# One maximum per bank of scores instead of one per pair of banks, in the second cross attention

## The edit

`scores` signals after each bank (two heads) instead of after both, and waits ahead of each bank for the maximum of that bank of the step before. `maxima` has two reductions, each 128x512 from one bank, with a wait and a signal of its own, in place of one of 128x1024. The counts in `turn_max` double.

```diff
             def turn_max(i, st, hf):
-                pe.wait_ge(sig("max4_ready"), nth(i, st, G2, 4 * hf + 4))
+                pe.wait_ge(sig("max4_ready"), nth(i, st, 2 * G2, 8 * hf + 8))
...
-                need(pe, "max4_ready", nth(i, st, G2, u))
                 for hh in range(4):
+                    if hh % 2 == 0:
+                        need(pe, "max4_ready", nth(i, st, 2 * G2, 2 * u - 1 + hh // 2))
                     for c in range(2):
                         last = nc.tensor.matmul(psum[64 * c:64 * c + 64, 2 + hh // 2, (hh % 2) * S:(hh % 2 + 1) * S],
                                                 Q4[:, st % 4, 4 * u + hh, 64 * c:64 * c + 64], KM4[:, st % 4, c, u, :], start=True, stop=True)
-                last.then_inc(sig("s4_ready"), 1)
+                    if hh % 2:
+                        last.then_inc(sig("s4_ready"), 1)
...
             def maxima(i, st, u):
-                dve.wait_ge(sig("s4_ready"), nth(i, st, G2, u + 1))
-                src = psum[:, 2:4, :].rearrange("p a (h k) -> p (a h) k", h=2)
-                nc.vector.tensor_reduce(max4[:, st % 2, 4 * u:4 * u + 4], src, AX.X, ALU.max, negate=True).then_inc(sig("max4_ready"), 1)
+                for n in range(2):
+                    dve.wait_ge(sig("s4_ready"), nth(i, st, 2 * G2, 2 * u + n + 1))
+                    src = psum[:, 2 + n, :].rearrange("p (h k) -> p h k", h=2)
+                    nc.vector.tensor_reduce(max4[:, st % 2, 4 * u + 2 * n:4 * u + 2 * n + 2], src, AX.X, ALU.max,
+                                            negate=True).then_inc(sig("max4_ready"), 1)
```

## The computation

```python
q = X @ Wq.T + bq                     # X is the layer norm of x
k = encoder_output @ Wk.T + bk
v = encoder_output @ Wv.T + bv
scores = einsum('bgrqd,bgkd->bgrqk', q, k) / sqrt(16)
scores = where(mask, -inf, scores)
out = einsum('bgrqk,bgkd->bgrqd', softmax(scores), v)
x = x + tanh(g) * (out @ Wo.T + bo)
```

## Baseline

| | us |
|---|---|
| median of 3 runs (3639.6 to 3641.79) | 3640.35 |
| the profiled execution's own time | 3640.45 |
| its span in the trace | 3638.7 |
| TensorE busy | 2964.6 |
| VectorE busy | 2587.6 |
| ScalarE busy | 1659.0 |
| the 128 instructions of `maxima` (1013.7 to 1438.2 us) | 156.0 |

### Profiler output for the unedited kernel

The page is one execution under the profiler, slowest core; times in us unless marked ns, Lnnn a source line. Parts: engine busy times, 40 slices in busy tenths (PEclk is TensorE's granted clock), DMA queues, the critical chain, the costliest instruction groups (busy, mean ns, idle before and its releaser), DMA issues.

```text
span 3638.7 us, 50394 instructions
## 1 busy us (share of the span) xinstructions
PE 2964.6 (81%) x18610; PEld 1737.3 (48%) x18610; DVE 2587.6 (71%) x4515; ACT 1659.0 (46%) x2581; POOL 853.8 (23%) x1293
## 2 busy tenths in 40 slices
PE   3899899883778888388888643899999999998998
PEld 1333466662344444166666521444444444444565
DVE  4799769999756565688888735677777777776433
ACT  3000044444335555048788853444444444455343
POOL 2444200000000000025666661222222222221000
PEclk8899999996889999699999866999999999999999
DMA  7222112121201010300000003000000000002000
GB/s 260 83 85 70 33 56 65 60 63 53 62 22 24 23 24 10 124 1 1 1 1 1 1 20 121 7 6 1 6 7 1 6 7 1 7 28 68 12 17 17
DMA packets 52642, 132.51 MB, mean 36 GB/s; under 512 B 6416, under 2 KB 19536, under 8 KB 51152
## 3 DMA queue, kind: packets, MB, share of 16 engines
q1 hardware_dynamic: 43216, 96.11, 8.6%
q10 hardware_dynamic: 9216, 33.56, 3.0%
HBM read 119.03 MB, written 4.19 MB: 34 GB/s over the span
## 4 chain that ended last, share of the span: by engine, by line
PE 37%; DVE 17%; issue 10%; ACT 7%; POOL 1%; DMA 1%; SPq 0%; DVEq 0%; ACTq 0%; POOLq 0%
PE psum L1091 11%; PE psum L1890 4%; PE psum L2349 3%; PE psum L2390 3%; ACT area_g L1963 3%; PE psum L1902 2%; PE psum L2374 2%; DVE area_c L2017 2%; PE psum L1313 2%; PE psum L1332 2%; PE psum L2359 2%; DVE area_a L1649 2%; PE psum L1292 1%; PE psum L1921 1%; DVE small L2656 1%
## 5 line engine op out<-in xcount | busy, mean ns | idle before, releaser
L1963 ACT ACTIVATE area_g<-area_a 128x2048 bf16<-128x2048 f32 x156 | 310.6, 1996 | 36.7 <-DVE area_a L2035 29.3
L1890 PE MATMUL psum<-area_c,ident_bf 128*128 128x128 bf16 x3584 | 245.4, 232 | 92.3 <-DVE area_c L2017 92.2
L2656 DVE TENSOR_REDUCE small<-psum 128x1 f32<-128x384 f32 (+1 forms) x256 | 159.0, 621 | 189.4 <-PE psum L2350 189.4
L513 PE MATMUL psum<-area_b,area_g 128*128 128x512 f32 x640 | 279.9, 597 | 16.1 <-DVE area_g L462 8.1
L172 POOL TENSOR_TENSOR rstd<-mean_var,eps_col 128x2 f32<-128x2 f32 x65 | 16.3, 251 | 1155.5 <-DVE mean_var L579 527.4
L1890 PEld LDWEIGHTS psum<-area_c,ident_bf 128*128 128x128 bf16 x3584 | 228.3, 105 | 121.4 <-DVE area_c L2017 114.7
L657 PE MATMUL psum<-xT_high,area_a 128*128 128x256 f16 x1024 | 238.0, 281 | 1.4 <-DVE xT_low L594 1.4
L657 PE MATMUL psum<-xT_low,area_a 128*128 128x256 f16 x1024 | 237.5, 280 | 0.0
L2349 PE MATMUL psum<-area_b,stage 128*128 128x512 f32 (+1 forms) x512 | 234.5, 540 | 0.0
L1091 PE MATMUL psum<-area_a,xT_high 128*128 128x512 f16 x640 | 195.0, 387 | 42.2 <-DVE partial_sums L2589 40.3
L2500 ACT ACTIVATE area_g<-psum 128x384 f16<-128x384 f32 (+1 forms) x256 | 139.3, 544 | 168.7 <-PE psum L2359 166.6
(11 more groups left out here) (385 smaller groups left out, 7322.3 us busy)
## 6 DMA issues: line engine op xcount, KB each, us to landing
stage<-in_w ACTq DMA_DIRECT2D x24, 512.0 KB, 4.4
stage<-in_w SPq DMA_DIRECT2D x24, 512.0 KB, 3.7
area_g<-in_toeplitz SPq DMA_DIRECT2D x32, 256.0 KB, 3.4
area_b<-in_ctxT SPq DMA_DIRECT2D x16, 512.0 KB, 4.0
area_b<-area_b SPq DMA_DIRECT2D x24, 256.0 KB, 3.7
x_stream<-in_x SPq DMA_DIRECT2D x4, 1024.0 KB, 9.0
area_c<-in_ctxT SPq DMA_DIRECT2D x4, 1024.0 KB, 15.8
area_g<-in_ctx SPq DMA_DIRECT2D x8, 512.0 KB, 4.8
```

The lines of the kernel that those rows point to most:

```text
L513: last = nc.tensor.matmul(psum[:, 4 * par + m, :], toep[:, par, (m - k) * P:(m - k + 1) * P], kv[:, par, k, :], start=(k == 0), stop=(k == m))
L1890: last = nc.tensor.matmul(psum[:, 1, t_ * P:(t_ + 1) * P], identb[:, :], above5[:, t_, c * P:(c + 1) * P], start=(c == 0), stop=(c == KE - 1))
L1963: nc.scalar.activation(junk5[t_], z5[b % 3][:, t_, :], ACT.Sign, bias=fine5[:, par, t_:t_ + 1], scale=-1.0, accum_out=signs5[:, t_:t_ + 1] ...
L2656: nc.vector.tensor_reduce(nmax6[:, n % 2:n % 2 + 1], psum[:, 2 + n % 2, 0:nk], AX.X, ALU.min).then_inc(sig("nmax6_ready"), 1)
```

## On the chip

Run time stayed within half a per cent, down by 0.18%.

| | before | after |
|---|---|---|
| median of 22 runs each, us | 3643.03 | 3637.57 |
| range, us | 3633.37 to 3650.72 | 3625.05 to 3642.9 |
| ratio, 95% interval | | 0.9982 [0.9975, 0.999] |
| profiled execution / its span, us | 3640.45 / 3638.7 | 3639.34 / 3637.5 |

The ratio is a gain of 6.5 us, or 0.18% (the two medians lie 5.5 us apart); applied to the 3640.35 us from which the forecast started it gives 3633.8 us. That is inside the stated range, and just short of "faster by over 0.2%", the outcome that the forecast held most likely (0.62 against 0.33 for "within 0.2%"). Executions of one kernel scatter by some 17 us, more than the effect, so the two traces are compared stage by stage: single spans differ by only 1.2 us, because stages that the change doesn't touch took 2 us longer ahead of stage 4 and about 4 us longer behind it in the trace of after.

What follows compares the result with a forecast made beforehand. It took the first tile as bound by TensorE and VectorE alternating through one buffer, and the loop as mostly limited by TensorE. 3640.35 - 6.5 (first tile) - 1.5 (loop) gave about 3632 us, range 3626.5 to 3637.5.

Steps and rivals of the forecast that it cites:

- The first tile, 6.5 us forecast: Ahead of the loop: cutting the one-buffer ring in two takes a step from 2.38 to 1.42 us, about 6.5 us gained.
- a bank's own ring: First tile: one bank's reduction 0.69, half the scores 0.53 and about 0.1 us make 1.32 us, below VectorE's 1.42.
- The second reduction, 0.16 us forecast on the loop's path: Loop: reductions end 1.38 - 1.22 = 0.16 us later, counted once to twice at 12 waits ahead of the maxima's transpose.
- The loop, "about 1.5 us gained": Loop, TensorE mostly the limit: 4 us gained ahead of scores, 2 to 4 us lost ahead of transposes, net about 1.5.
- 34 waits ahead of the scores: Loop: TensorE waits 16.1 us in all for maxima; first bank's scores slip under the second reduction, 34 x 0.12 = 4 us gained.
- the forecast's loss: Loop: at 12 waits ahead of the maxima's transpose, longer reductions cost 0.16 to 0.32 us each, 2 to 4 us lost.
- The way to the other side: Loop: nearly all later maxima on the chain, 120 x 0.16 = 19 us lost against 6.5 gained, near 3653 us; slower 0.05.

## Review

### Why the prediction was right, and where its loop missed

The main cause of the measured 0.9982 (6.5 us, against 8.0 forecast) is the first tile: its eight steps run ahead of the loop with no other work, and TensorE and VectorE took turns through one pair of PSUM banks. With the split in that tile alone the kernel took 0.9974 [0.9965, 0.9983] and, with the loop left untouched in every instruction, 0.9985 [0.9976, 0.9994] of the time before; with the split in the loop alone it took 1.0001 [0.9992, 1.001].

- **The first tile, 6.5 us forecast: right in cause and size, its step partly by luck.** The trace has 6.66 us gained. The forecast took a step from 2.38 us to 1.42, with VectorE's two reductions of 0.69 us as the limit and a bank's own ring at 1.32. The trace has 1.43 us, but the ring is the limit: the four matmuls of a bank take 0.64 us and not half of the 1.06 that eight take, because two of them take 0.42 and the next two start 0.21 after the first, and 0.69 + 0.64 + 0.1 of handovers is 1.43. VectorE's two reductions take 1.29 us together and leave it 0.14 us idle. Two wrong sizes cancelled. Both sides of the split work for the gain: with VectorE starting early but TensorE waiting for both banks, a step took 2.02 us and gave 2.5 us. The Trainium skill, "PSUM — Partial Sum Buffer", section "Summary: rules for kernel authors", advises for reading PSUM while a matmul runs to use a different bank and to "sem-guard by bank"; this trace agrees, with TensorE's wait ahead of a step down from 1.32 to 0.19 us.
- **The second reduction, 0.16 us forecast on the loop's path: mis-sized.** The forecast doubled a single reduction's 0.69 us to 1.38. Two in a row take 1.28 us against 1.22 for the whole one, because the second starts 0.61 us after the first: 0.06 us. The Trainium skill, "VectorE: DVE Perf Modes", section "The DRAIN you can't avoid", says that a next operation that isn't held starts earlier than the pipeline's emptying; the 1.28 against 2 x 0.68 agrees.
- **The loop, "about 1.5 us gained": this is the step that missed.** The forecast gave each of 34 waits ahead of the scores a gain of 0.12 us, as if it stayed, less 2 to 4 us for longer reductions ahead of the transpose of the maxima. The scores do end 0.3 us earlier, but TensorE then waits that much longer for VectorE at that transpose (11.2 to 15.2 us in all). That rise has the size of the forecast's loss and another cause: in the stretch read from both traces an eviction of ScalarE and VectorE's work behind it set the end, and the split moves neither; the reductions end only 0.06 us later. Two neighbouring tiles without a fall of the clock took 54.32 to 54.49 us before and 54.27 to 54.47 with the split. With two reductions but one signal and one wait they took 0.4 to 0.5 us more, so the overlap wins just that back. Only the last three tiles, with less work between, became shorter: 55.66 against 56.74 us. At the full clock the loop thus does give about 1 us, near the forecast but not from the waits that it named.
- **What the forecast didn't have: the clock.** Granted TensorE clock of 0.57 to 0.66 over some 4 us made single tiles 1.5 to 1.8 us longer, 4 times in the three traces with one reduction per step in the loop, 12 times in the three with the split (6 and 13 with the stretch ahead of the first update of x). The mean granted clock of 11 runs each agrees: 0.9284 for the whole change, 0.9302 with the split in the first tile alone. On the same chip the whole change took 3637.36 us and the first tile alone 3633.52. If that holds, the split of the loop costs about 3 us; the intervals of the two ratios, [0.9987, 1.0005] and [0.9976, 0.9994], still overlap, so the cost in time is likely and not shown.
- **The way to the other side**, 19 us lost by the extra instructions, didn't come: they cost 0.06 us each and the early start pays for them.

The size of the whole change is itself loose: 0.9982 [0.9975, 0.999] in one set of runs and 0.9996 [0.9987, 1.0005] in another. The second would have given 3638.9 us, outside the forecast's range of 3626.5 to 3637.5, so that the total fell into it is partly luck. The 6.66 us of the first tile are in every trace that splits it; what lies in the loop varies.

### What to carry to other kernels

Where two engines take turns through one buffer with nothing else to do, cut the buffer in two, with a signal each way for each half: the step falls from the sum of both engines' times for the whole buffer to the sum for one half (here 2.38 to 1.43 us), or, not tested here, to the time of the engine with more to do where that is longer. Read the time of a half from a trace: half of the matmuls took 0.64 us where eight took 1.06, and the second reduction added 0.6 us and not 0.69. Where other work fills the gaps, a long total of waits at one place promises little; follow the engine that is waited for to its next wait, since time won at one wait is often spent at the next. Here the split pays in the eight steps ahead of the loop, and a prologue can have it without the loop.

### What the runs showed of the hardware

- Two reductions of 128x512 from PSUM in a row took 1.28 us, one of 128x1024 took 1.22: cutting one in two cost 0.06 us, where two times the 0.68 us of a single one would cost 0.14.
- A handover took 0.04 us from TensorE to VectorE and 0.06 us back. With TensorE's signal raised by two and waited for at its second count, the first of these took 0.11 us.
- At the lower clock four of the scores' matmuls (128x256) took 0.64 us and eight 1.06; at the full clock 0.41 and 0.63.
- The granted clock fell to its lower level (1.2 of 2.4 GHz) after short waits of TensorE in tiles that were else busy, not at the same place in each run: behind the same wait of 1.36 us its mean over some 4 us was 0.58 in one tile and 1.00 in another. The Trainium skill, "TensorE: Matmul & The Clock Gate", section "A second HAM failure mode: psum-queue depth-cycling", describes a kernel whose short idles between groups of matmuls make the clock swing. These tiles agree as far as the falls come after such waits, of 0.8 to 1.45 us, and cost 1.5 to 1.8 us each.
